# Small constants behind x's conversion, and feed-forward loads spread around the first norm's reciprocals

## The diff under test

ACT issues only the projection scales ahead of its two conversions of x; the table, s32, identity and mask follow behind them. The table gets its own semaphore, and the waits that need only the table wait on that. POOL issues the feed-forward weights in three pairs: the first ahead of the first normalisation's reciprocals, the second behind the first reciprocal, the third behind the second.

```diff
@@ semaphores
-        res_in, const_in, scale_in, s32_in = sem("res_in"), sem("const_in"), sem("scale_in"), sem("s32_in")
+        res_in, table_in, const_in = sem("res_in"), sem("table_in"), sem("const_in")
+        scale_in, s32_in = sem("scale_in"), sem("s32_in")
@@ gpsimd
                 elif what == "cross_q":
...
-                        pool.wait_ge(const_in, 48)
+                        pool.wait_ge(table_in, 16)
...
-            for n in range(len(f_in)):
-                load_ffn(n)
+            load_ffn(0)
+            load_ffn(1)
...
                 elif what == "rstd1":
                     reciprocal_deviation(0, p)
+                    load_ffn(2 * p + 2)
+                    load_ffn(2 * p + 3)
@@ scalar
-            act.dma_start(s32[:], s_out).then_inc(s32_in, 16)
             act.dma_start(sc_qkv[:], s_qkv).then_inc(scale_in, 16)
-            for dst, src in ((table, table_d), (ident, ident_d), (mask32, mask_d)):
-                act.dma_start(dst[:], src).then_inc(const_in, 16)
             for arrived, ks in zip(x_in, X_HALVES):
                 act.wait_ge(arrived, 16)
                 nc.scalar.activation(xh[:, ks, :], x32[:, ks, :], ACT.Copy).then_inc(xh_ready, 1)
+            act.dma_start(table[:], table_d).then_inc(table_in, 16)
+            act.dma_start(s32[:], s_out).then_inc(s32_in, 16)
+            for dst, src in ((ident, ident_d), (mask32, mask_d)):
+                act.dma_start(dst[:], src).then_inc(const_in, 16)

             act.wait_ge(s32_in, 16)
```

More of the change, by code:

```diff
@@ L480, in _ @@
                 elif what == "mask":
-                    act.wait_ge(const_in, 48)
+                    act.wait_ge(const_in, 32)
                     nc.scalar.activation(identb[:], ident[:], ACT.Copy)
@@ L648, in _ @@
                     if g == 0:
-                        dve.wait_ge(const_in, 48)
+                        dve.wait_ge(table_in, 16)
                     m, out, done = (1, k_js[:], k_crossed) if what == "cross_k" else (0, k_rot[:, par], k_rotated)
@@ L871, in _ @@
                     if g == 0:
-                        pe.wait_ge(const_in, 48)
+                        pe.wait_ge(const_in, 32)
                     for t in range(TILES):
```

## The program it belongs to

```python
q = x @ dequant(q_codes, q_scales)      # 32 heads of 128; k and v have 8 heads
q, k = rope(q), rope(k)
x = layernorm(x + softmax(q @ k.T * scale + causal) @ v @ dequant(o_codes, o_scales))
x = layernorm(x + cross(ctx, x, ctx))   # softmax over the 512 channels of x
gate, up = (x @ Wg.T) * ag, (x @ Wu.T) * au
x = layernorm(x + (silu(gate) * up) @ Wd.T * ad)
```

## Where the time went without the edit

| | before |
|---|---|
| median of 3 runs | 217.53 us (216.77 to 218.11) |
| the profiled execution | 218.21 us |
| its span, slowest core | 216.4 us |
| spans of the eight cores | 212.3 to 216.4 us |
| PE, DVE, ACT, POOL busy | 85%, 79%, 65%, 38% of the span |
| chain that ended last | PE 64%, ACT 10%, DVE 9%, issue 7%, POOL 4%, DMA 4% |
| DMA | 26.84 MB, 124 GB/s over the span |

### Its profile

The page is one execution under the profiler, slowest core; times in us unless marked ns, Lnnn a source line. Parts: engine busy times, 40 slices in busy tenths (PEclk is TensorE's granted clock), DMA queues, the critical chain, the costliest instruction groups (busy, mean ns, idle before and its releaser), DMA issues.

```text
span 216.4 us, 4558 instructions; the slowest of 8 cores (212.3 to 216.4 us)
## 1 busy us (share of the span) xinstructions
PE 184.7 (85%) x1528; PEld 126.3 (58%) x1528; DVE 170.6 (79%) x371; ACT 140.5 (65%) x376; POOL 81.2 (38%) x97
## 2 busy tenths in 40 slices
PE   7185695879999999999999979998789888999970
PEld 2053474665866756866667646543357677777840
DVE  0469969899999999999999985445999976434384
ACT  2525548869789599598696996631899965433420
POOL 8315246255273472462543543154444311000002
PEclk9859888899999999999999996999999999999997
DMA  5999999997999999999991600007999910000002
GB/s 114 172 172 167 169 168 229 148 210 182 201 156 143 211 188 164 196 240 172 216 205 23 195 0 0 0 3 122 158 147 152 206 28 0 3 0 3 0 3 97
DMA packets 8086, 26.84 MB, mean 124 GB/s; under 512 B 1184, under 2 KB 1632, under 8 KB 8064
## 3 DMA queue, kind: packets, MB, share of 16 engines
q0 software_dynamic: 3744, 14.81, 41.6%
q1 hardware_dynamic: 3696, 11.35, 22.7%
q10 hardware_dynamic: 624, 0.39, 0.9%
HBM read 40.77 MB, written 0.59 MB: 191 GB/s over the span
## 4 chain that ended last, share of the span: by engine, by line
PE 64%; ACT 10%; DVE 9%; issue 7%; POOL 4%; DMA 4%; POOLq 0%; DVEq 0%; ACTq 0%
PE ring L837 11%; PE ring L838 10%; PE ps_s L864 7%; PE acc L849 5%; PE acc L850 5%; PE acc L851 5%; DMA w<-in_w_qkv 4%; PE ps_o L893 3%; PE acc L981 2%; ACT prob L496 2%; ACT part L558 2%; PE acc L982 2%; PE ring L973 2%; PE ring L972 2%; PE ps_p L882 2%
## 5 line engine op out<-in xcount | busy, mean ns | idle before, releaser
L837 PE MATMUL ring<-xh,w 128*128 128x256 f16 x192 | 48.6, 289 | 14.3 <-issue 8.4
L633 DVE SCALAR_TENSOR_TENSOR part<-ring,sc_qkv,part 128x256 f32<-128x256 f32 x96 | 45.4, 478 | 4.5 <-ACT part L478 3.9
L838 PE MATMUL ring<-xl,w 128*128 128x256 f16 x192 | 48.5, 289 | 0.0
L478 ACT ACTIVATE part<-ring,sc_qkv 128x256 f32<-128x256 f32 x48 | 22.9, 478 | 28.1 <-PE ring L838 27.9
L837 PEld LDWEIGHTS ring<-xh,w 128*128 128x128 f16 x192 | 20.2, 105 | 27.8 <-issue 17.6
L416 POOL TENSOR_TENSOR q_rot<-q_rot,q_sw 128x512 f32<-128x512 f32 x16 | 20.7, 1294 | 41.4 <-ACT q_sw L505 29.2
L338 POOL TENSOR_TENSOR q_js<-q_all,table 128x512 f32<-128x512 f32 x16 | 20.3, 1270 | 24.1 <-DVE q_all L633 23.4
L849 PE MATMUL acc<-wo,oh 128*128 128x512 f16 x64 | 24.9, 388 | 0.1
L850 PE MATMUL acc<-wo_low,oh 128*128 128x512 f16 x64 | 24.8, 387 | 0.0
L851 PE MATMUL acc<-wo,ol 128*128 128x512 f16 x64 | 24.8, 387 | 0.0
L838 PEld LDWEIGHTS ring<-xl,w 128*128 128x128 f16 x192 | 19.8, 103 | 3.2
(11 more groups left out here) (137 smaller groups left out, 460.9 us busy)
## 6 DMA issues: line engine op xcount, KB each, us to landing
s_rows<-s_parts SPq DMA_DIRECT2D x8, 1024.0 KB, 17.6
w<-in_w_qkv POOLq DMA_DIRECT2D x6, 768.0 KB, 15.5
wo<-in_w_out POOLq DMA_DIRECT2D x8, 512.0 KB, 18.5
w<-in_w_ffn POOLq DMA_DIRECT2D x5, 768.0 KB, 17.6
w<-in_w_qkv POOLq DMA_DIRECT2D x6, 256.0 KB, 11.7
x<-in_x_t SPq DMA_DIRECT2D x2, 256.0 KB, 5.7
r<-in_x_nat SPq DMA_DIRECT2D x1, 512.0 KB, 17.9
x<-in_ctx_nat SPq DMA_DIRECT2D x1, 512.0 KB, 12.3
```

Source lines behind the costliest of these rows:

```text
L478: nc.scalar.activation(part[:, n % 3, 0, :], ring[2 * n % RING][:, 0:TOK], ACT.Copy, scale=sc_qkv[:, g, i, 0:1]).then_inc(act_scaled, 1)
L633: nc.vector.scalar_tensor_tensor(out, ring[(2 * n + c // 2) % RING][:, c % 2 * TOK:(c % 2 + 1) * TOK], sc_qkv[:, g, block_i, c:c + 1], par ...
L837: nc.tensor.matmul(out, lhs, xh[:, c, :], start=True, stop=False)
L838: m = nc.tensor.matmul(out, lhs, xl[:, c, :], start=False, stop=True)
```

## Expected

Bound at the head by the chain getting first projections into their sums, at attention's end by DVE statistics, POOL reciprocal, DVE normalisation; +3.7 - 1.15 = +2.5 us gives 220.0 us, range 216.6 to 222.3.

## Measured

The edit cost 2.6% of the run time.

| | before | after |
|---|---|---|
| median | 217.45 us (216.77 to 218.11, 4 runs) | 224.11 us (222.19 to 224.6, 4 runs) |
| ratio to before | | 1.0265, 95% interval 1.0225 to 1.0305 |
| spans of the eight cores, profiled execution | 212.3 to 216.4, mean 214.25 | 217.1 to 222.8, mean 219.82 |

The medians lie 6.7 us apart, the means of the eight spans 5.6 us.

A forecast was written before the change was run, and what follows sets the result against it.

The forecast's parts named there:

- a loss of 3.7 us at the head: Head: first scaling starts near 16, 4.5 us late; less 0.8 us caught up, about 3.7 us lost.
- Main cause: Head: ScalarE waits for s32, issued behind x's conversions and the table, before it scales; first scaling 4.5 us late.
- when s32 lands: Head: s32 issued at about 8.1, landing at 14; conversions 14 to 15.6, first scaling near 16.
- the catching up: Head: with three units and both weight pieces ready, the sums catch up some 0.8 us of 4.5.
- the normalisation: End of attention: two issues ahead, reciprocal at about 147.06 instead of 148.20, the chain behind it 1.15 us forward.
- the tail: Behind the reciprocal: last feed-forward transfers issued some 4 us later but needed late; no cost counted.
- The other way out: Head: s32 lands near 11.5, scaling about 1.5 us late, half caught up, norm's gain wins: 217.0 us; no own chance given.

## Afterwards

### Why the prediction was wrong

The prediction said 220.0 us, between 216.6 and 222.3: a loss of 3.7 us at the head and a gain of 1.15 us at the first normalisation. The kernel took 224.11 us, beside 217.45 before.

**Main cause, as forecast in kind.** ACT works its program in order. The change issues s32 behind x's conversion, at 7.5 us instead of 0.7 on the slowest core, while ACT's wait for s32 (the output scales) still stands ahead of its first scaling of a projected block. On the slowest core ACT stood 8.5 us there, and DVE's sums and PE, with its three banks full, stood behind it. In the mean of eight cores the first scaling started at 16.74 us instead of 10.68. With the head of the change alone the kernel took 224.33 us; with only the rotation table left behind the conversion, and s32, identity and mask ahead of it as before, 217.22 us.

**The step that failed: when s32 lands.** The prediction had s32 issued at about 8.1 and landing at 14, 5.9 us later, and the scaling 4.5 us late. It was issued at 7.46 on the slowest core and took 8.7 us, 7.9 to 9.0 us over the eight cores, and the scaling was 6.06 us late in the mean. That is the term that was mis-sized. The 5.3 us that the estimate leaned on were those of s32 as the first transfer of its queue, issued at 0.74, before the first weights (issued from 1.25 on). In the changed kernel the rotation table, issued just ahead of s32, itself took 8.1 us, and s32 landed 1.0 us behind it. No run issues s32 there without the table ahead, so how much of the 8.7 us is the table and how much the weights in flight stays open.

Cores have to be compared like with like here, since x lands late on some. In either kernel four cores convert x from 4.0 to 4.8 us on and four from 6.0 to 6.9, and not the same four. The later four start their first scaling at 11.50 us in the mean before and at 17.54 after, the earlier four at 9.86 before and at 15.93 after: 6.0 and 6.1 us either way.

The order in ACT's queue can be read from its landings on the slowest core: table at 15.2, s32 near 16.2, identity near 19.3, mask near 23.4. The mask, 32 KB in 128 rows, landed 4.2 us behind the identity; the identity, 64 KB in 128 rows, 3.1 us behind s32; and s32, 64 KB in 32 rows, 1.0 us behind the table. On all eight cores the order is the same (2.5 to 4.5, 1.6 to 3.1 and 0.5 to 1.0 us). So these times do not go by the bytes; s32 and identity suggest that they go by the number of rows. The Trainium skill, "DMA: Bandwidth & Descriptors", section "Queues, rings and completion order", says that each DMA engine takes turns between its queues a packet at a time. If so, a queue of small pieces beside the weights pays by the piece. These landings are in line with that; no run here isolates it. The Trainium skill, on the same page, section "Anatomy of one DMA — SWDGE (gpsimd) path", gives about 2.0 us of fixed cost for one transfer, for the path that GpSimd issues. Here the 256 KB stores of the result, issued by SP with nothing beside them, landed in 2.0 us, but among the weights that figure would have misled: 8.7 us were measured for 64 KB.

**The step that failed: the catching up.** The prediction let the sums catch up 0.8 us, from three full banks and weights that had landed. They caught up nothing that shows: from the first scaling to the first residual sum (the end of attention) it was 132.28 us before and 132.41 after. With the head of the change alone the first scaling came 6.18 us later and the mean span of the timed executions was 6.31 us longer (220.53 against 214.22). The stretch differs by some tenths between profiled executions (132.61 with the spread of the feed-forward transfers alone, whose head is that of the kernel before), so less than that cannot be excluded. PE had stood over 7 us on the slowest core and came back at 1.2 GHz (granted clock 0.50 from 10 to 20 us, 0.67 from 20 to 30, against 0.72 and 0.83 on the slowest core before). From the first scaling to the fourth it took 5.07 us before in the mean, 5.38 on the five cores that did not stop at the mask and 6.20 on the three that did. So a part went to the second gate, told next. The rest, 0.3 us, may be the lower clock, but the kernel with the spread alone took 5.35 us there with an untouched head, so it cannot be told from scatter.

**What the prediction did not see: a second gate.** Identity and mask also moved behind the conversion, and ACT converts the mask after its third scaling. With s32 put back first and the mask left behind, ACT stood 3.9 to 7.1 us at the mask on every core and the kernel took 221.5 us; with the mask's conversion then placed later in ACT's order, all transfers unchanged, it took 217.11 us. In the changed kernel this gate is mostly hidden behind the one for s32: ACT still stood there on three of eight cores, 1.25 to 1.57 us. Taking it away while s32 stayed late gave nothing (224.7 us). The two do not add. Against the kernel with only the table late (217.22 us), s32 late costs 7.5 us (224.7), the mask late 4.3 us (221.5) and both together 6.9 us (224.11). By the mean spans of the timed executions, which the slowest core does not set, it is 6.6, 4.6 and 6.3 us (219.70, 217.64 and 219.42 less 213.08). The reason is that both transfers are issued at nearly the same moment, and behind the longer wait the shorter is nearly over.

**The step that held: the normalisation.** Two issues ahead of the reciprocal instead of six were to bring it 1.15 us forward. From the residual sum to the reciprocal it took 1.98 us instead of 3.11, 1.13 less. With the spread alone the kernel took 217.33 us beside 218.24, ratio 0.9935 (0.9896 to 0.9973).

**What the prediction put at nothing: the tail.** It let everything behind the reciprocal move forward unchanged, since the late feed-forward transfers are needed late. From the reciprocal to the end the mean over the cores was 68.69 us after and 68.51 with the spread alone, against 68.18 before. In the changed kernel all of this fell on the four cores whose x lands late, 1.04 us each in the mean, nearly what the reciprocal had won; what causes it is not shown. The slowest core is one of these four, and three of them also stood at the second gate (0.45 us more to the first residual in the mean of the four). So their spans grew by 6.40 us (6.04 + 0.45 - 1.13 + 1.04), where those of the other four grew by 4.75.

Over all eight cores the parts are 6.06 + 0.13 - 1.13 + 0.51 = 5.57 us, the difference of the mean spans (219.82 less 214.25); they add up by construction. The time itself follows the late four and rose by 6.7.

**The other way out.** The prediction's rival had s32 landing near 11.5 because less crowds the start, and the gain at the normalisation winning. On no core could ACT convert it before 14.0 us: from 10 to 20 us the DMA engines were as full as before (a share of 1.03 against 1.04, slowest cores).

### What to carry to other kernels

When a load is moved later, look for every wait on it in the program order of each engine, and move the consumer too: a wait near the front of an in-order engine holds everything behind it, and a second gate can hide behind the first. Take the landing time from a transfer in the same place of the same queue and at the same traffic, not from the first of the kernel, and look at rows as well as bytes. Do not count on full buffers to catch up after a stand without a row that shows it: three full banks gave back nothing here. Where the slowest core sets the time, follow the cores that start late, not the mean.

### What the runs showed beside this

PE stood in cross attention on some cores, most of them with the feed-forward transfers spread, waiting for nothing that the profile names. Timeline of PE on the slowest core of the changed kernel:

```profile
171.66 0.39 PE L936 MATMUL ring<-xh,ch 64*128 64x512 f16 x1
173.85 0.39 PE L936 MATMUL acc<-xh,ch 64*128 64x512 f16 x1 [1.80 <-issue]
```

The time from the first reciprocal to the end was 70.3 us on this core and 69.4 on another, 69.7 on one core with the spread alone, and 71.2 and 69.2 on two cores of the kernel with the mask's conversion placed later, which has the spread too. On the core with 71.2 us the stand was 1.52 us, and the granted clock fell behind it (0.87 and 0.79 from 165 to 175 us). On the sixteen cores without the spread it was 68.8 at most.

The packed traces show what PE most likely waited for: its own instructions. The profile lists a queue that moves instructions only, in blocks of 16 KB (packets, MB, share of the 16 DMA engines' span):

```profile
q8 instruction: 13, 0.21, 0.4%
```

On this core a block of it started at 170.87 us, and the matmul that had stood started at 173.85, 2.98 us behind. In the eight kernels, 64 cores, an idle time of over 0.3 us stands ahead of this matmul on twelve cores, and each time the matmul is the same one, the 503rd from the end. On those twelve it started 2.2 to 3.0 us behind the start of the block, and on none of the 64 did it start less than 2.2 us behind it. No run isolates this.

Eleven of the twelve are among the 48 cores with the feed-forward transfers spread, with up to 1.8 us; one is among the 16 without, with 0.4 us. So few cores don't settle whether the spread delays the blocks.

On the changed kernel's slowest core the stand is 1.8 us, more than the 1.13 us won at the reciprocal. The gain of the spread on top of the late head hardly shows in the time of the slowest core (224.33 us without it, 224.11 with it), while the mean span of the timed executions shows it in full (220.53 and 219.42 us, 1.11 less).
